# Attention over 1024 tokens in fp32: two of the eight key tiles of the probabilities are transposed by DMA as pairs of f16 values

## The chip, the cores and the metric

The kernel runs on all 8 cores of one Trainium2 chip, one image of the batch on each; the cores don't exchange data. The metric is the time of the slowest core in microseconds (us) of device time.

## What is computed

Two layers, each a group norm, an attention with 8 heads of 64 channels over the 32x32 = 1024 positions of an image with 512 channels, a projection and the addition of the input. Cut from the reference (first layer; the second is the same with other weights):

```python
xn = group_norm(x, norm_w, norm_b)                       # 32 groups of 16 channels
qkv = jnp.einsum('oc,bchw->bohw', qkv_w, xn).reshape(B, 3 * C, T) + qkv_b[None, :, None]
q, k, v = jnp.split(qkv.reshape(B * heads, 3 * ch, T), 3, axis=1)
w = jnp.einsum('bct,bcs->bts', q * scale, k * scale)     # 1024 x 1024 per head
w = jax.nn.softmax(w.astype(jnp.float32), axis=-1)
a = jnp.einsum('bts,bcs->bct', w, v)
h = jnp.einsum('oc,bchw->bohw', proj_w, a.reshape(B, C, H, W)) + proj_b[None, :, None, None]
return x + h
```

All in fp32. The kernel keeps that precision by splitting each operand of a product into a high part and the rest, and adding up to three products (high by high, high by rest, rest by high).

## The kernel before

Every engine has its own instruction list, written out by hand, and the engines meet only through semaphores (`s_...`). A layer has a start (group norm, the first q/k projection, v), a main loop, and an end (projection of the output).

**The main loop** goes over g = 0 to 63 plus LAG = 3: a row tile g is 128 of the 1024 query positions of head g // 8. On TensorE (PE), pass g does: `transpose(g - 3)`, eight 128x128 blocks (one per key tile) of the normalised probabilities of tile g - 3 into the PSUM tile `ps_t`, four in each of its two banks; `scores(g)`, four matmuls of 512 columns into `ps_s`; three matmuls of a q/k projection of a coming head (`project_qk`, tile `ps_qk`); and for g mod 4 = 2 also `probs_v(k)`, k = (g - 6) // 4, which multiplies four row tiles (512 query columns) by v: eight matmuls of the high parts (`probs_t`, weights `v_view` with 128 columns: v high and v rest) and eight half-width ones (`probs_t_low`, weights `v_short` of 64 columns, in turn into the lower and the upper half of the partitions of `ps_pv`). A group of four passes thus repeats, 16 times in each layer.

The other engines, per row tile: VectorE (DVE) takes the row maximum (`row_max`, `neg_max`, 1024 columns), ScalarE (ACT) the exponential with its row sum (`exp`, tile `probs`, three buffers), DVE the reciprocal (`row_inverse`), GpSimd (POOL) the scaling (`normalise`, in place in `probs`). After the transposes ACT copies each bank as high part (`probs_high`, into `probs_t`) and DVE subtracts (`probs_low`, into `probs_t_low`). DVE's order in pass g is: `probs_low(g - 3)` twice, `out_sum` if g mod 4 = 0, `row_inverse(g - 1)`, `row_max(g)`. ACT's is: `probs_high(g - 3)` twice, `qk_high`, `exp(g - 1)`, `qk_out`, `copy_out`, `weight_high`, each of the last in the passes where it occurs; in passes with g mod 4 = 2 `exp(g)` follows in the same pass.

Once per group: `copy_out` (ACT) and `out_sum` (DVE) take `ps_pv` to `head_out`, and `split_out` (POOL, pass g mod 4 = 1) copies that (L363) and subtracts (L366). `qk_out`, `qk_high` (ACT) and `qk_low` (POOL, L350) split a projected piece of q/k into `qk_part`, and SyncE (SP) puts it with five DMAs into `k_lh` and `q_parts`. In 11 of the 16 groups of the first layer and 10 of the second (`SPLIT_AT`, always g mod 4 = 0) a weight tile is split too: `weight_high` on ACT, `weight_low` on POOL, after which SP reloads the buffer `raw` (`next_unit`).

What releases what, in the rows of this case: the transposes of a tile wait for `normalise` of it (`s_norm`) and, bank by bank, for `probs_low` of the tile before (`s_plow`); `scores(g)` wait for `exp(g - 2)`; `probs_v` waits for the high copies of its last row tile (`s_phigh`) and then for `s_plow`.

## Time and profile before

| | |
|---|---|
| time, median of 3 runs | 547.29 us (546.85 to 547.85) |
| the profiled execution's own time | 547.43 us |
| its span, first to last instruction, slowest core | 545.6 us |
| spans of the eight cores | 540.8 to 545.6 us |
| busy: PE, PE weight loads | 521.8, 405.8 us |
| busy: DVE, ACT, POOL | 397.7, 389.8, 305.5 us |
| DMA | 38.44 MB, mean 70 GB/s |

The time of the execution is the span and 1.8 us around it. Busy times are sums over the span. Matmuls are pipelined, so the busy time of one matmul reads longer than the spacing between two: in what follows a block's cost is read from the start of the block to the start of the next.

### The profile page before, as it was taken

Reading aid. Unit: us, or ns where it says so; the run is one execution under the profiler, and the core shown is the slowest. Engines: PE = TensorE matmul, PEld = TensorE weight load, DVE = VectorE, ACT = ScalarE, POOL = GpSimd, SP = SyncE. Lnnn points to the kernel's source line nnn. Section 1 sums busy time; section 2 is a strip of 40 time slices with the busy share of each in tenths; the row PEclk is TensorE's granted clock in tenths of the full one; section 3 lists DMA queues with packets and bytes.
Section 4 is the critical chain, followed back from the end, with each engine's and each line's share of the span. In section 5 each row is a group of like instructions: output and inputs, shape, how many; then the busy total and the mean of one; then the engine's idle time right before and its main releaser. Section 6 shows DMA issues by size and latency. Waiting matters only on the chain.

```text
span 545.6 us, 8062 instructions; the slowest of 8 cores (540.8 to 545.6 us)
## 1 busy us (share of the span) xinstructions
PE 521.8 (96%) x2848; PEld 405.8 (74%) x2848; DVE 397.7 (73%) x671; ACT 389.8 (71%) x689; POOL 305.5 (56%) x283
## 2 busy tenths in 40 slices
PE   1999999999999999999989999999999999999997
PEld 1777777777777777777668877777777777777775
DVE  3834888888888888887483378887788887778853
ACT  2366888788888888876224588888888888888730
POOL 1743656566666666655363154656666666655421
PEclk9999999999999999999999999999999999999999
DMA  7134423233333333300000823323333222222004
GB/s 221 40 86 128 106 46 85 63 80 86 87 81 82 81 79 78 77 1 1 0 2 6 207 59 78 76 60 79 77 78 79 58 59 59 58 59 58 2 5 150
DMA packets 21656, 38.44 MB, mean 70 GB/s; under 512 B 3440, under 2 KB 3568, under 8 KB 21616
## 3 DMA queue, kind: packets, MB, share of 16 engines
q1 hardware_dynamic: 21184, 37.50, 28.4%
q10 hardware_dynamic: 432, 0.42, 0.3%
q8 instruction: 23, 0.38, 0.3%
q14 instruction: 17, 0.14, 0.1%
HBM read 10.65 MB, written 2.10 MB: 23 GB/s over the span
## 4 chain that ended last, share of the span: by engine, by line
PE 70%; DVE 17%; ACT 6%; issue 3%; POOL 2%; DMA 1%; SPq 0%; POOLq 0%; ACTq 0%
PE ps_t L827 16%; PE ps_s L810 14%; PE ps_qk L747 11%; PE ps_pv L845 9%; DVE neg_max L623 6%; DVE probs_t_low L635 6%; PE ps_s L890 5%; PE ps_pv L851 5%; PE ps_s L758 4%; PE ps_s L786 3%; ACT probs L455 3%; DVE head_out L648 2%; ACT probs_t L466 2%; DMA xin<-x 1%; PE ps_qk L786 1%
## 5 line engine op out<-in xcount | busy, mean ns | idle before, releaser
L344 POOL TENSOR_SCALAR probs<-probs,row_inv 128x1024 f32<-128x1024 f32 x128 | 143.8, 1124 | 150.4 <-DVE row_inv L629 143.1
L455 ACT ACTIVATE probs<-ps_s,neg_max 128x1024 f32<-128x1024 f32 x128 | 143.7, 1122 | 50.0 <-DVE neg_max L623 48.9
L635 DVE TENSOR_TENSOR probs_t_low<-ps_t,probs_t 128x512 f16<-128x512 f32 x256 | 164.1, 683 | 15.2 <-ACT probs_t L466 13.8
L466 ACT ACTIVATE probs_t<-ps_t 128x512 fp32r<-128x512 f32 x256 | 139.2, 596 | 26.6 <-PE ps_t L827 26.6
L623 DVE TENSOR_REDUCE neg_max<-ps_s 128x1 f32<-128x1024 f32 x128 | 154.4, 1206 | 0.0
L810 PE MATMUL ps_s<-k_lh,q_parts 128*128 128x512 f32 x512 | 149.4, 413 | 0.0
L827 PEld LDWEIGHTS ps_t<-cst,probs 128*128 128x128 f32 x1024 | 113.6, 140 | 41.6 <-issue 20.2
L827 PE MATMUL ps_t<-cst,probs 128*128 128x128 f32 x1024 | 138.9, 277 | 3.1 <-DVE probs_t_low L635 2.3
L810 PEld LDWEIGHTS ps_s<-k_lh,q_parts 128*128 128x128 f32 x512 | 86.9, 189 | 11.6 <-ACT probs L455 0.7
L747 PE MATMUL ps_qk<-xn,wqk 128*128 128x512 f32 x336 | 94.9, 393 | 0.0
L747 PEld LDWEIGHTS ps_qk<-xn,wqk 128*128 128x128 f32 x336 | 62.9, 188 | 15.0 <-ACT qk_full L430 0.7
L629 DVE RECIPROCAL row_inv<-row_sum 128x1 f32<-128x1 f32 x128 | 20.7, 162 | 67.9 <-ACT probs L455 64.4
L845 PE MATMUL ps_pv<-probs_t,va 128*128 128x512 f32 x256 | 63.4, 390 | 0.0
L845 PEld LDWEIGHTS ps_pv<-probs_t,va 128*128 128x128 f32 x256 | 48.0, 188 | 10.7
L350 POOL TENSOR_TENSOR qk_part<-qk_full,qk_part 128x512 fp32r<-128x512 f32 x32 | 41.0, 1280 | 21.8 <-ACT qk_part L441 19.9
L366 POOL TENSOR_TENSOR va<-head_out,va 64x512 fp32r<-64x512 f32 x32 | 41.1, 1283 | 2.7
L890 PE MATMUL ps_s<-va,wvp 128*128 128x512 f32 x150 | 38.3, 401 | 1.4 <-POOL va L366 1.1
L399 ACT ACTIVATE xn<-xin,g_shift,g_scale 128x512 fp32r<-128x512 f32 x16 | 12.3, 810 | 30.6 <-DVE g_shift L562 30.6
L890 PEld LDWEIGHTS ps_s<-va,wvp 128*128 128x128 f32 x150 | 27.0, 188 | 9.0 <-POOL va L366 1.9
L851 PE MATMUL ps_pv<-probs_t_low,v_short 128*64 128x512 f16 x256 | 33.7, 385 | 0.0
L363 POOL TENSOR_SCALAR va<-head_out 64x512 fp32r<-64x512 f32 x32 | 19.7, 617 | 17.7 <-DVE head_out L648 15.1
L616 DVE TENSOR_TENSOR va<-ps_s,va 128x512 fp32r<-128x512 f32 x16 | 11.1, 692 | 25.0 <-ACT va L447 25.0
(58 smaller groups left out, 417.3 us busy)
## 6 DMA issues: line engine op xcount, KB each, us to landing
k_lh<-qk_part SPq DMA_DIRECT2D x64, 128.0 KB, 2.3
q_parts<-qk_part SPq DMA_DIRECT2D x32, 256.0 KB, 3.1
q_parts<-qk_part SPq DMA_DIRECT2D x64, 128.0 KB, 3.1
raw<-weights SPq DMA_DIRECT2D x31, 256.0 KB, 2.7
out<-xin SPq DMA_DIRECT2D x8, 256.0 KB, 2.1
xin<-x SPq DMA_DIRECT2D x3, 512.0 KB, 12.5
xin<-x SPq DMA_DIRECT2D x2, 256.0 KB, 5.7
raw<-weights ACTq DMA_DIRECT2D x1, 256.0 KB, 9.1
```

The source lines that it names most:

```text
L344: nc.gpsimd.tensor_scalar(probs[:, s, :], probs[:, s, :], row_inv[:, g % 4:g % 4 + 1], PROB_SCALE, ALU.mult, ALU.mult).then_inc(s_norm, 1)
L366: nc.gpsimd.tensor_tensor(a_view[r, h // 2, 1, cols], head_out[r, :], a_view[r, h // 2, 0, cols].bitcast(F32), ALU.subtract).then_inc(s_o, 1)
L455: nc.scalar.activation(probs[:, g % LAG, :].rearrange("p (b n) -> p b n", b=2), ps_s[:, b:b + 2, :], ACT.Exp, bias=neg_max[:, g % 4:g % 4 ...
L466: nc.scalar.activation(probs_t[:, 4 * b:4 * b + 4, q:q + P], ps_t[:, b, :].rearrange("p (k q) -> p k q", k=4), ACT.Copy).then_inc(s_phigh, 1)
L623: nc.vector.reduce_max(neg_max[:, g % 4:g % 4 + 1], ps_s[:, b:b + 2, :], AX.XY, negate=True).then_inc(s_max, 1)
L635: nc.vector.tensor_tensor(probs_t_low[:, 4 * b:4 * b + 4, q:q + P], ps_t[:, b, :].rearrange("p (k q) -> p k q", k=4), probs_t[:, 4 * b:4 * ...
L747: last = nc.tensor.matmul(ps_qk[:, :], wqk[:, h % 2, w, P * (j % CT):P * (j % CT) + P], xn[:, v, j % CT, HALF * k:HALF * k + HALF], start= ...
L810: last = nc.tensor.matmul(ps_s[:, b + k, :], q_parts[:, w, s, P * qt:P * qt + P], k_lh[:, s, HALF * k:HALF * k + HALF], start=w == 0, stop ...
L827: last = nc.tensor.transpose(ps_t[:, b, P * k:P * k + P], probs[:, g % LAG, P * c:P * c + P], ident)
L845: nc.tensor.matmul(ps_pv[:, :], v_view[:, h, kt, :], probs_t[:, kt, :], start=kt == 0, stop=False)
L851: last = nc.tensor.matmul(ps_pv[r, :], v_short[:, h, kt, :], probs_t_low[:, kt, :], start=False, stop=kt >= QT - 2)
L890: mm = nc.tensor.matmul(bank, wvp[:, o, w, P * ct:P * ct + P], a_view[:, ct, v, HALF * k:HALF * k + HALF], start=i in firsts, stop=i in lasts)
```

## The change

KD = 2 of the eight key tiles (columns 0 to 255 of `probs`) are no longer transposed by TensorE.

- POOL, after `normalise(g - 1)`, splits these 256 columns into an f16 value and an f16 rest (`split_pair`, tile `pair`, three buffers).
- SP issues one transposing DMA per row tile (`flip_pair`, 128x512 f16, 128 KB), which writes four 128x128 blocks into `pair_t`. In SP's order the q/k puts of a pass with g mod 4 = 1 and a weight reload stand ahead of that pass's flip.
- `transpose` does six blocks (three per bank); `probs_high` and `probs_low` go over 384 columns per bank, not 512.
- `probs_v` does six full-width products from `probs_t`, waits for the four flips (`s_pair`), does two from `pair_t` (weights `v_two`, bf16: v and its second part), then ten half-width ones in place of eight.
- v of the two tiles is cut into three bf16 parts (`v_one`, `v_minus_one`, `v_next`, `v_last`) at the start of each layer; `exp(0)` waits for the last of them, as the rest is kept in a buffer of `probs`.
- `exp(g)` waits for `split_pair(g - 3)`, which still reads the buffer.
- `weight_low` of the main loop moves from POOL to DVE, to the end of the same pass; the copy of `split_out` moves from POOL to ACT (`out_high`), after `exp(g - 1)` and ahead of `weight_high`.

```diff
+KD = 2
+KP = QT - KD
+KB = KP // 2
+CD = P * KD
...
+        pair = sb("pair", [P, LAG, 2, CD], F16)
+        pair_t = sb("pair_t", [P, 2, 2 * KD, HALF], F16)
+        v_two = sb("v_two", [P, HEADS, KD, P], BF16)
+        v_third = sb("v_third", [P, HEADS, KD, CH], BF16)
...
+            def flip_pair(n, g):
+                sp.wait_ge(s_ptwo, G * n + g + 1)
+                k, q = g // 4, P * (g % 4)
+                if NG * n + k >= 2:
+                    sp.wait_ge(s_pv, NG * n + k - 1)
+                sp.dma_start_transpose(pair_t[:, k % 2, :, q:q + P],
+                                       pair[:, g % LAG, :, :].rearrange("p w n -> p (w n)")).then_inc(s_pair[g % 4], 16)
             for n in range(N):
                 put_qk(n, 0, 0)
                 for i in range(RAW):
                     next_unit(n, i)
                 put_qk(n, 0, 1)
                 next_unit(n, RAW)
-                for i in range(2, 2 * HEADS):
-                    put_qk(n, i // 2, i % 2)
-                    if 4 * i - 4 in SPLIT_AT:
-                        after = SPLIT_AT[4 * i - 4] + RAW
+                for g in range(G):
+                    i = g // 4 + 2
+                    if g % 4 == 1 and i < 2 * HEADS:
+                        put_qk(n, i // 2, i % 2)
+                    if g in SPLIT_AT:
+                        after = SPLIT_AT[g] + RAW
                         if n < N - 1 or after < FIRST_NEXT:
                             next_unit(n, after)
+                    flip_pair(n, g)
...
+                def split_pair(g):
+                    s, before = g % LAG, G * n + g - LAG
+                    pool.wait_ge(s_norm, G * n + g + 1)
+                    if before >= 0:
+                        pool.wait_ge(s_pair[before % 4], 16 * (before // 4 + 1))
+                    nc.gpsimd.tensor_scalar(pair[:, s, 0, :], probs[:, s, 0:CD], 1.0, 1.0, ALU.mult,
+                                            ALU.mult).then_inc(s_pone, 1)
+                    pool.wait_ge(s_pone, G * n + g + 1)
+                    nc.gpsimd.tensor_tensor(pair[:, s, 1, :], probs[:, s, 0:CD], pair[:, s, 0, :],
+                                            ALU.subtract).then_inc(s_ptwo, 1)
...
+                def v_last(t):
+                    pool.wait_ge(s_vtwo, KD * n + t + 1)
+                    nc.gpsimd.tensor_tensor(v_third[:, :, t, :], v_rest[:, t, :].rearrange("p (h c) -> p h c", h=HEADS),
+                                            v_two[:, :, t, CH:P], ALU.subtract).then_inc(s_vthird, 1)
...
-                    pool.wait_ge(s_osum, NG * n + k + 1)
-                    nc.gpsimd.tensor_scalar(a_view[r, h // 2, 0, cols], head_out[r, :], 1.0, 1.0,
-                                            ALU.mult, ALU.mult).then_inc(s_ohigh, 1)
...
+                v_last(0)
+                v_last(1)
...
                         normalise(g - 1)
+                        split_pair(g - 1)
                     if g in SPLIT_OUT_AT:
-                        split_out(SPLIT_OUT_AT[g], s_norm, G * n + g)
-                    if g in SPLIT_AT and (n < N - 1 or SPLIT_AT[g] < FIRST_NEXT):
-                        weight_low(n, SPLIT_AT[g])
-                split_out(NG - 1, s_norm, G * n + G)
+                        split_out(SPLIT_OUT_AT[g], s_ptwo, G * n + g)
+                split_out(NG - 1, s_ptwo, G * n + G)
...
+                    if g == 0:
+                        act.wait_ge(s_vthird, KD * (n + 1))
+                    if g >= LAG:
+                        act.wait_ge(s_ptwo, G * n + g - LAG + 1)
...
-                    nc.scalar.activation(probs_t[:, 4 * b:4 * b + 4, q:q + P],
-                                         ps_t[:, b, :].rearrange("p (k q) -> p k q", k=4), ACT.Copy).then_inc(s_phigh, 1)
+                    nc.scalar.activation(probs_t[:, KB * b:KB * b + KB, q:q + P],
+                                         ps_t[:, b, 0:P * KB].rearrange("p (k q) -> p k q", k=KB),
+                                         ACT.Copy).then_inc(s_phigh, 1)
...
+                def out_high(k):
+                    h = k // 2
+                    r = slice(CH * (h % 2), CH * (h % 2) + CH)
+                    act.wait_ge(s_osum, NG * n + k + 1)
+                    nc.scalar.activation(a_view[r, h // 2, 0, HALF * (k % 2):HALF * (k % 2) + HALF], head_out[r, :],
+                                         ACT.Copy).then_inc(s_ohigh, 1)
...
+                    if g in SUM_AT:
+                        out_high(SUM_AT[g])
...
-                    nc.vector.tensor_tensor(probs_t_low[:, 4 * b:4 * b + 4, q:q + P],
-                                            ps_t[:, b, :].rearrange("p (k q) -> p k q", k=4),
-                                            probs_t[:, 4 * b:4 * b + 4, q:q + P].bitcast(F32),
+                    nc.vector.tensor_tensor(probs_t_low[:, KB * b:KB * b + KB, q:q + P],
+                                            ps_t[:, b, 0:P * KB].rearrange("p (k q) -> p k q", k=KB),
+                                            probs_t[:, KB * b:KB * b + KB, q:q + P].bitcast(F32),
                                             ALU.subtract).then_inc(s_plow, 1)
...
+                def weight_low(i):
+                    dve.wait_ge(s_whigh, units_done(n, i))
+                    if i == 1:
+                        dve.wait_ge(s_wlow, units_done(n, 0))
+                    parts = unit_parts(i)
+                    nc.vector.tensor_tensor(parts[:, 1, :], raw[:, i % RAW, :], parts[:, 0, :].bitcast(F32),
+                                            ALU.subtract).then_inc(s_wlow, 1)
...
+                    if g in SPLIT_AT and (n < N - 1 or SPLIT_AT[g] < FIRST_NEXT):
+                        weight_low(SPLIT_AT[g])
...
-                        for k in range(4):
-                            c = 4 * b + k
+                        for k in range(KB):
+                            c = KD + KB * b + k
...
-                        for kt in range(4 * b, 4 * b + 4):
+                        for kt in range(KB * b, KB * b + KB):
...
+                    for j in range(4):
+                        pe.wait_ge(s_pair[j], 16 * (NG * n + k + 1))
+                    for kt in range(KD):
+                        nc.tensor.matmul(ps_pv[:, :], v_two[:, h, kt, :], pair_t[:, k % 2, kt, :], start=False, stop=False)
                     pe.wait_ge(s_plow, 2 * G * n + 8 * k + 8)
-                    for kt in range(QT):
+                    for kt in range(KP):
                         r = slice(CH * (kt % 2), CH * (kt % 2) + CH)
-                        last = nc.tensor.matmul(ps_pv[r, :], v_short[:, h, kt, :], probs_t_low[:, kt, :], start=False,
-                                                stop=kt >= QT - 2)
+                        nc.tensor.matmul(ps_pv[r, :], v_short[:, h, kt, :], probs_t_low[:, kt, :], start=False, stop=False)
+                    for kt in range(KD):
+                        nc.tensor.matmul(ps_pv[0:CH, :], v_third[:, h, kt, :], pair_t[:, k % 2, kt, :], start=False,
+                                         stop=kt == KD - 1)
+                        last = nc.tensor.matmul(ps_pv[CH:P, :], v_two[:, h, kt, 0:CH], pair_t[:, k % 2, KD + kt, :],
+                                                start=False, stop=kt == KD - 1)
                     last.then_inc(s_pv, 1)
```

On SP, from one reload in the main loop to the next, where two groups in a row have one. Before (raw are the weight buffers, the others the puts of q and k):

```order
L264 DMA raw<-weights 128x512
L254 DMA k_lh<-qk_part 64x512 x2
L258 DMA q_parts<-qk_part 64x2x512
L258 DMA q_parts<-qk_part 64x512 x2
L264 DMA raw<-weights 128x512
```

With the change, the same stretch:

```order
L280 DMA raw<-weights 128x512
L305 DMA_TRANSPOSE pair_t<-pair 128x4x128
L270 DMA k_lh<-qk_part 64x512 x2
L274 DMA q_parts<-qk_part 64x2x512
L274 DMA q_parts<-qk_part 64x512 x2
L305 DMA_TRANSPOSE pair_t<-pair 128x4x128 x3
L280 DMA raw<-weights 128x512
```

Four flips stand in each group: that of tile g mod 4 = 3 directly ahead of the reload, that of tile 0 behind it, those of tiles 1 to 3 behind the puts.

On POOL, from a weight split of the main loop to the q/k split of the next group. Before:

```order
L328 TENSOR_TENSOR wqk<-raw,wqk 128x512
L344 TENSOR_SCALAR probs<-probs,row_inv 128x1024
L363 TENSOR_SCALAR va<-head_out 64x512
L366 TENSOR_TENSOR va<-head_out,va 64x512
L350 TENSOR_TENSOR qk_part<-qk_full,qk_part 128x512
```

With the change:

```order
L375 TENSOR_SCALAR probs<-probs,row_inv 128x1024
L387 TENSOR_SCALAR pair<-probs 128x256
L390 TENSOR_TENSOR pair<-probs,pair 128x256
L415 TENSOR_TENSOR va<-head_out,va 64x512
L402 TENSOR_TENSOR qk_part<-qk_full,qk_part 128x512
```

The weight split and the copy of `head_out` are gone, and each scaling is followed by the two operations of `split_pair`.

On DVE, the pass g mod 4 = 0 of a group with a weight split and the pass after it. Before (L635 is `probs_low`, L648 `out_sum`, L623 `row_max`):

```order
L635 TENSOR_TENSOR probs_t_low<-ps_t,probs_t 128x4x128 x2
L648 SCALAR_TENSOR_TENSOR head_out<-ps_pv,head_half 64x512
L629 RECIPROCAL row_inv<-row_sum 128x1
L623 TENSOR_REDUCE neg_max<-ps_s 128x1
L635 TENSOR_TENSOR probs_t_low<-ps_t,probs_t 128x4x128 x2
```

With the change:

```order
L731 TENSOR_TENSOR probs_t_low<-ps_t,probs_t 128x3x128 x2
L754 SCALAR_TENSOR_TENSOR head_out<-ps_pv,head_half 64x512
L725 RECIPROCAL row_inv<-row_sum 128x1
L719 TENSOR_REDUCE neg_max<-ps_s 128x1
L743 TENSOR_TENSOR wqk<-raw,wqk 128x512
L731 TENSOR_TENSOR probs_t_low<-ps_t,probs_t 128x3x128 x2
```

The weight split stands between the maximum and the next `probs_low`.

## Rows read from the trace of the kernel before

**Rows 1.** The page, part 1: busy us, share of the span, instructions.
```profile
PE 521.8 (96%) x2848; PEld 405.8 (74%) x2848; DVE 397.7 (73%) x671; ACT 389.8 (71%) x689; POOL 305.5 (56%) x283
```

**Rows 2.** Timeline of TensorE: start us, us, engine, line, operation [idle before it, releaser].
```profile
66.70 1.09 PE L827 MATMUL ps_t<-cst,probs 128*128 128x128 f32 x8
...
114.26 1.16 PE L827 MATMUL ps_t<-cst,probs 128*128 128x128 f32 x8 [0.19 <-DVE probs_t_low L635]
...
119.78 1.09 PE L827 MATMUL ps_t<-cst,probs 128*128 128x128 f32 x8
120.63 1.17 PE L810 MATMUL ps_s<-k_lh,q_parts 128*128 128x512 f32 x4
121.65 0.85 PE L747 MATMUL ps_qk<-xn,wqk 128*128 128x512 f32 x3
122.33 1.03 PE L827 MATMUL ps_t<-cst,probs 128*128 128x128 f32 x8
...
127.41 1.17 PE L827 MATMUL ps_t<-cst,probs 128*128 128x128 f32 x8
...
130.03 1.97 PE L845 MATMUL ps_pv<-probs_t,va 128*128 128x512 f32 x8
131.93 1.05 PE L851 MATMUL ps_pv<-probs_t_low,v_short 128*64 128x512 f16 x8
132.92 1.09 PE L827 MATMUL ps_t<-cst,probs 128*128 128x128 f32 x8
```

**Rows 3.** Timeline of ScalarE, the same group.
```profile
120.49 1.08 ACT L466 ACTIVATE probs_t<-ps_t 128x512 fp32r<-128x512 f32 x2
...
124.08 1.12 ACT L455 ACTIVATE probs<-ps_s,neg_max 128x1024 f32<-128x1024 f32 x1
...
125.19 0.62 ACT L407 ACTIVATE wvp<-raw 128x512 fp32r<-128x512 f32 x1
125.71 1.07 ACT L466 ACTIVATE probs_t<-ps_t 128x512 fp32r<-128x512 f32 x2
126.70 1.12 ACT L455 ACTIVATE probs<-ps_s,neg_max 128x1024 f32<-128x1024 f32 x1
```

**Rows 4.** Timeline of VectorE, the same group.
```profile
121.11 1.29 DVE L635 TENSOR_TENSOR probs_t_low<-ps_t,probs_t 128x512 f16<-128x512 f32 x2 [0.33 <-ACT probs_t L466]
122.32 1.22 DVE L623 TENSOR_REDUCE neg_max<-ps_s 128x1 f32<-128x1024 f32 x1
123.60 1.29 DVE L635 TENSOR_TENSOR probs_t_low<-ps_t,probs_t 128x512 f16<-128x512 f32 x2
124.80 0.67 DVE L648 SCALAR_TENSOR_TENSOR head_out<-ps_pv,head_half 64x512 f32<-64x512 f32 x1
...
125.47 1.20 DVE L623 TENSOR_REDUCE neg_max<-ps_s 128x1 f32<-128x1024 f32 x1
126.59 1.27 DVE L635 TENSOR_TENSOR probs_t_low<-ps_t,probs_t 128x512 f16<-128x512 f32 x2
```

**Rows 5.** Timeline of both layers' starts: gn_apply on POOL, gn_low on VectorE.
```profile
28.18 2.03 POOL L321 TENSOR_SCALAR probs<-xin,g_scale,g_shift 128x512 f32<-128x512 f32 x2 [0.55 <-DVE g_shift L562]
29.03 0.69 DVE L571 TENSOR_TENSOR xn<-probs,xn 128x512 fp32r<-128x512 f32 x1 [0.96 <-POOL probs L321]
...
276.91 1.51 POOL L321 TENSOR_SCALAR probs<-xin,g_scale,g_shift 128x512 f32<-128x512 f32 x2 [0.57 <-DVE g_shift L562]
```

**Rows 6.** The page, part 5, POOL: count | busy us, mean ns | idle before.
```profile
L344 POOL TENSOR_SCALAR probs<-probs,row_inv 128x1024 f32<-128x1024 f32 x128 | 143.8, 1124 | 150.4 <-DVE row_inv L629 143.1
...
L366 POOL TENSOR_TENSOR va<-head_out,va 64x512 fp32r<-64x512 f32 x32 | 41.1, 1283 | 2.7
...
L363 POOL TENSOR_SCALAR va<-head_out 64x512 fp32r<-64x512 f32 x32 | 19.7, 617 | 17.7 <-DVE head_out L648 15.1
```

**Rows 7.** The page, part 6: DMA issues, KB each, median us to landing.
```profile
k_lh<-qk_part SPq DMA_DIRECT2D x64, 128.0 KB, 2.3
...
q_parts<-qk_part SPq DMA_DIRECT2D x64, 128.0 KB, 3.1
```

69 lines of the change are left out of this document (51 added, 18 removed).

## Prediction

> **What bounds the kernel now.** I read the page first. TensorE is busy 521.8 us of a span of 545.6 [rows 1], so the end is set by TensorE, unless another engine makes it wait; a 96% share can hide waits that are short and regular. So I then read the timeline of each engine through one group of four row tiles in the first layer. I name the four passes of the main loop by g mod 4: I3, I0, I1, I2, beginning with I3, where the run of transposes follows probs_v; tile (3) is one with index 3 mod 4, and so on.
>
> TensorE's order repeats exactly: transposes, scores, a piece of q/k projection, and in I2 probs_v. From the transposes at 66.70 to those at 119.78 are four groups, 53.08 us, so 13.27 each; the group from 119.78 to 132.92 takes 13.14 [rows 2]. The longer ones have a row like that at 114.26, where the transposes of I2 wait for VectorE's probs_t_low [rows 2]. 32 groups are 425 of 547 us, and what a group costs decides the case.
>
> In the same group ScalarE and VectorE [rows 3, 4] form a ring that is about as long as TensorE's work. Copy of the transposes (120.49), subtraction (121.11), row maximum (122.32), subtraction of the next tile (123.60), out_sum (124.80), reciprocal, maximum (125.47), subtraction (126.59), and its first half releases the transposes of I2 at 127.41. The other two groups of the four take (53.08 - 2 x 13.14)/2 = 13.40: there VectorE is 0.26 us late (they belong to the odd heads, where out_sum writes the other half of the partitions). So a shorter TensorE alone would not bring all of its gain: three engines are tied within 0.3 us.
>
> **The change part by part, per group.**
>
> *TensorE.* A block of 8 transposes takes 1.03 us, of which the last takes about 0.28 [rows 2]: 0.109 apiece at their spacing. Two fewer in each of four blocks: 8 x 0.109 = -0.87. The eight full-width products stay eight (six from probs_t, two from the DMA's tile). The half-width ones become ten: eight go from 131.93 to 132.92, 0.123 apiece, so +0.25. The sum is 13.14 - 0.62 = 12.52. The four extra waits cost nothing if the data is there; one more gap between blocks would be at most 0.1.
>
> *ScalarE.* Copies of three tiles for four. An exponential of 1024 columns takes 1.12, a pair of copies of 512 takes 1.08 [rows 3]: 128 columns are at most 0.14, I take 0.13, so -0.27 per pair and -1.07 per group. out_high is new: 0.52 at the cadence of weight_high (125.19 to 125.71) [rows 3]. It waits for out_sum, and behind it stand weight_high, the next copies and the next exponential.
>
> *VectorE.* The same -0.27 per pair. weight_low is new in 21 of 32 groups (11 reload splits in the first layer, 10 in the second), 0.69 by gn_low, which has the same shape and both inputs in SBUF [rows 5].
>
> *The ring with the new durations*, from the start of the transposes of I3: first copy 0.6, subtraction 1.1, maximum 2.0, subtraction 3.3, out_sum 4.3, exponential of (3) 3.7 to 4.8, reciprocal 4.96, maximum 5.04, subtraction of (1) 6.2, first half ready for the transposes of I2 at 6.9. TensorE arrives at 2.33 + 2.29 + 2.33 = 6.95. So a group without a reload is TensorE's own 12.5; its odd heads are 0.1 to 0.2 later, say 12.7 with the extra gap. In a group with a reload, out_high runs from 5.0, weight_high from 5.5 to 6.2, weight_low from 6.2 to 6.9, and only then the subtraction: transposes at 6.9 + 0.82 - 0.13 = 7.6, and with 0.8 + 1.0 + 0.7 + 1.9 + 1.2 behind them [rows 2] the group ends at 13.2, in odd heads 13.3 to 13.4. So the reload groups, two thirds of all, gain nothing: 13.3 against 13.27. The weight split was hidden on GpSimd, and on VectorE it stands in the ring.
>
> *GpSimd.* Two operations per tile on 256 columns. No row has these shapes. The convert: 0.62 for 512 columns of the same operation, so 0.31 to 0.62, taken 0.36. The subtraction: 1.28 for 512 columns, so 0.64 if it goes by columns, 1.28 if it doesn't; taken 0.70, as the scaling of 1024 columns takes 1.12 against 0.62 for 512, so these operations go mostly by columns [rows 6]. Per tile 1.12 + 0.36 + 0.70 with three gaps of 0.09 is 2.46; four of them, one subtraction of out and one of q/k at 1.37 are 12.6. That is what TensorE needs: GpSimd would be full as well, although the copy of out and weight_low (taken off it) are left out of this sum already. The new wait of an exponential for the split three tiles before is covered: the exponential of (1) starts near 9.8, the split of (2) is done near 5.4.
>
> Where VectorE reads two SBUF inputs GpSimd stands still: the pair of gn_apply takes 1.51 us at 276.91 and 2.03 at 28.18, with one gn_low of 0.69 beside it [rows 5]. So each weight_low on VectorE adds 0.5 to GpSimd: 13.1 in a reload group. (The Trainium skill, "Advanced Engine Details and Errata", GPSIMD Details, names this conflict, for VectorE instructions with two SBUF inputs. By it the moved split comes back as a wait of GpSimd; the rows agree.)
>
> *SyncE and the DMAs.* 128 transposing DMAs of 128 KB. The chain to probs_v: scaling of (3) from 5.2 to 6.3, split done 7.55, issue 7.65. TensorE wants the tile after six products of probs_v, at 9.35 + 1.44 = 10.8: 3.2 us are left. In a reload group it is issued at 8.2 and wanted at 11.5: 3.3 left. No row has such a DMA. The nearest, from SBUF to SBUF with 128 KB, take 2.3 (k_lh) and 3.1 (q_parts) from issue to landing [rows 7]; the transposing one writes in small pieces, so I take the upper, 3.1, which just fits. (The Trainium skill, "DMA: Bandwidth & Descriptors", Latency and other measured facts, gives 261 GB/s for a transposing DMA with a strided middle dimension; an estimate by it is 0.5 us for the bytes, on top of the fixed part.) In the queue a flip stands behind the puts of its pass, and qk_low comes some 0.4 later than now; the first scores of a head may wait 0.3 for k_lh, in some 5 groups that have no slack: 1.5 us in all.
>
> *Ends.* At the start of each layer two v tiles go through four more small steps, and the first exponential waits for the last of them. They run beside the 48 matmuls of project_v, some 11 us of TensorE (48 at 0.23, the spacing of scores), and a tile's four steps are some 3.2 us in a row (0.6, 0.7, 0.6, 1.3): nothing. The last three blocks of transposes of each layer save 0.2 each: -1.2.
>
> *Sum.* 21 x (13.3 - 13.27) = +0.6; 10 x (12.8 - 13.27) = -4.7, with 12.8 for the odd heads, the gap and GpSimd; ends -1.2; k_lh +1.5. That is -4, against the profiled execution's 547.43 (its span 545.6 and 1.8 around it), which stands 0.14 over the median of 547.29. So 543.
>
> **The rivals.**
> - *Forecast, faster, 0.45:* as above. With both bounds good (a put never late, weight_low mostly beside other work) 10 x 0.8 + 21 x 0.3 = 14 less: 533.
> - *The transposing DMA lands late, slower, 0.27.* Place: the wait for s_pair ahead of the two full-width products from pair_t. The margin is 3.2, and all engines are tied to the same ring, so every further us costs about 31. Break-even at 3.2 + 4/31, some 3.35 us. At 4.0: 31 x 0.75 = 23 more, 566. For it: the nearest row with strided parts already takes 3.1, and the four DMAs of a group share the DMA engines with puts of 768 KB. Against it: the flip of (3) is issued when no put is under way.
> - *GpSimd becomes the bound, slower, 0.14.* If its subtraction takes 0.95 in place of 0.70, GpSimd's group is 13.6, and with weight_low beside it 14.1: 10 x 0.3 + 21 x 0.8 = 20 more than now, 567; at 0.80 it is about even. For it: no slack is left by the sum above. Against it: the scaling goes by columns.
> - *The ring takes the whole gain, no change, 0.14.* If out_high and the waits hold up ScalarE in the even groups too, all groups stay at 13.2 to 13.3: 547, within 0.2% of before (1.1 us, about what a measurement of this kernel can tell from no change).
>
> **How the numbers follow.** The likeliest case gives 543, its own range being 533 to 546. The slower cases hold 0.41 and reach far; to leave out no more than 2 in 10 the range goes to 566, where the landing is 4.0 us. Faster by over 0.2% 0.46, within it 0.12, slower 0.42.
>
> **What would show it.** Blocks of six transposes 0.22 us shorter, half-width products at 1.23 us. Groups in two sizes, 12.5 to 12.8 without a weight_low on VectorE and about 13.3 with one. GpSimd with almost no idle time in the middle of a layer. Issue to landing of pair_t at most 3.2 us and no idle time of TensorE ahead of the bf16 products. The forecast is wrong if the landing is longer, if GpSimd's two operations together take over 1.2 us, or if reload groups are as short as the others.

## The result and the profile after

The changed kernel takes 545.55 us (median of 18 runs) against 547.14 for the kernel before in the same comparison: ratio 0.9971, 95% interval 0.9963 to 0.9979. It is faster by 0.29%, 1.6 us, where 4.1 us were forecast (547.14 to 543). The profiled run took 544.47, its slowest core 542.5. One execution of each kernel, at 592 and 603 us, had the cores of one die at a lower clock and is left out of the ratio.

The page of the changed kernel, core 4 (the slowest): part 1 first (busy us, share, instructions), then rows of part 5 (busy us, mean ns | idle before) and of part 6.

```profile
PE 504.6 (93%) x2656; PEld 374.7 (69%) x2656; DVE 382.7 (71%) x692; ACT 382.5 (70%) x721; POOL 407.8 (75%) x490
...
L375 POOL TENSOR_SCALAR probs<-probs,row_inv 128x1024 f32<-128x1024 f32 x128 | 144.3, 1127 | 34.6 <-DVE row_inv L725 25.8
...
L731 DVE TENSOR_TENSOR probs_t_low<-ps_t,probs_t 128x384 f16<-128x384 f32 x256 | 130.2, 550 | 17.8 <-ACT probs_t L537 15.1
L537 ACT ACTIVATE probs_t<-ps_t 128x384 fp32r<-128x384 f32 x256 | 111.2, 488 | 26.4 <-PE ps_t L937 25.3
...
L390 POOL TENSOR_TENSOR pair<-probs,pair 128x256 f16<-128x256 f32 x128 | 86.5, 676 | 10.7
...
L387 POOL TENSOR_SCALAR pair<-probs 128x256 f16<-128x256 f32 x128 | 58.9, 460 | 11.2
...
k_lh<-qk_part SPq DMA_DIRECT2D x64, 128.0 KB, 2.3
...
pair_t<-pair SPq DMA_TRANSPOSE x128, 2.5
```

TensorE lost 17 us of busy time [rows 1], and only 1.6 arrived at the end: the rest is waiting. GpSimd gained 102 us and its idle time ahead of the scaling fell from 150.4 [rows 6] to 34.6.

What TensorE waits for in the changed kernel (the view of waits, core 4: us in total, times, longest):

```profile
PE ps_t L937 <- DVE probs_t_low L731: 10.9, 20, 1.1
...
PE ps_s L920 <- issue: 4.0, 13, 0.6
...
PE ps_pv L961 <- DMA pair_t<-pair: 1.6, 2, 1.2
```

The first row is mostly the wait behind weight_low (e5_early below takes it from 10.9 to 1.9), the second the first scores of a head, whose k_lh has not landed (shown by e8_order below), the third a late flip.

The group that answers to [rows 2 to 4], with a reload, on TensorE, VectorE and GpSimd (timelines of core 4):

```profile
118.97 0.87 PE L937 MATMUL ps_t<-cst,probs 128*128 128x128 f32 x6
...
126.62 0.92 PE L937 MATMUL ps_t<-cst,probs 128*128 128x128 f32 x6 [0.27 <-DVE probs_t_low L731]
...
130.38 0.61 PE L961 MATMUL ps_pv<-pair_t,v_two 128*128 128x512 f16 x2
130.91 0.84 PE L967 MATMUL ps_pv<-probs_t_low,v_short 128*64 128x512 f16 x6
...
132.12 0.66 PE L937 MATMUL ps_t<-cst,probs 128*128 128x128 f32 x4
```
```profile
124.03 1.21 DVE L719 TENSOR_REDUCE neg_max<-ps_s 128x1 f32<-128x1024 f32 x1
125.17 0.84 DVE L743 TENSOR_TENSOR wvp<-raw,wvp 128x512 fp32r<-128x512 f32 x1
125.93 1.01 DVE L731 TENSOR_TENSOR probs_t_low<-ps_t,probs_t 128x384 f16<-128x384 f32 x2
```
```profile
124.35 1.12 POOL L375 TENSOR_SCALAR probs<-probs,row_inv 128x1024 f32<-128x1024 f32 x1
125.56 0.71 POOL L387 TENSOR_SCALAR pair<-probs 128x256 f16<-128x256 f32 x1
126.36 0.68 POOL L390 TENSOR_TENSOR pair<-probs,pair 128x256 f16<-128x256 f32 x1
127.28 1.13 POOL L375 TENSOR_SCALAR probs<-probs,row_inv 128x1024 f32<-128x1024 f32 x1 [0.24 <-DVE row_inv L725]
```

The ten half-width products go from 130.91 to 132.12, 1.21 us. weight_low stands between the row maximum and the next subtraction, the transposes wait for that subtraction, and the group has 13.15 us against 13.14 before. The convert on GpSimd, 0.41 elsewhere, takes 0.71 beside weight_low.

To see where the gain went I cut each core's timeline at six marks (first product of project_v of either layer; first and last block of transposes that follows probs_v in either layer). Between the first and the last such block of a layer lie 14 whole groups. Means over 8 cores, us:

| stretch | before | after | difference |
|---|---|---|---|
| start to project_v | 34.54 | 34.58 | 0.0 |
| to the first group | 31.04 | 32.03 | +1.0 |
| 14 groups, first layer | 183.94 | 181.79 | -2.15 |
| last group to project_v of the second layer | 48.49 | 48.74 | +0.25 |
| to the first group | 30.84 | 32.11 | +1.27 |
| 14 groups, second layer | 183.94 | 182.16 | -1.8 |
| to the end | 30.42 | 29.60 | -0.8 |

The groups and the end bring 4.75 us, somewhat more than was forecast for everything. The starts of the two layers and the stretch between them take 2.5 back. (Of the second start's 1.27, 0.1 is a flip that lands late on one core.)

At the start, TensorE and VectorE of the changed kernel (core 4):

```profile
59.79 0.84 PE L857 MATMUL ps_qk<-xn,wqk 128*128 128x512 f32 x3
61.65 0.92 PE L937 MATMUL ps_t<-cst,probs 128*128 128x128 f32 x6 [1.01 <-DVE probs_t_low L731]
```
```profile
58.82 1.20 DVE L719 TENSOR_REDUCE neg_max<-ps_s 128x1 f32<-128x1024 f32 x1
59.94 1.09 DVE L743 TENSOR_TENSOR wqk<-raw,wqk 128x512 fp32r<-128x512 f32 x1
60.95 1.01 DVE L731 TENSOR_TENSOR probs_t_low<-ps_t,probs_t 128x384 f16<-128x384 f32 x2
```

The first weight_low of the layer, in pass 4, has 1.09 us here, and TensorE waits 1.01 for what stands behind it.

Between the layers two cores of the same execution differ. Core 4, then core 6:

```profile
280.80 0.48 PE L836 MATMUL ps_pv<-g_spread,cst 128*128 128x1 f32 x2 [1.06 <-DVE g_spread L632]
281.15 2.91 PE L896 MATMUL ps_s<-wvp,xn 128*128 128x512 f32 x6
```
```profile
281.21 0.38 PE L836 MATMUL ps_pv<-g_spread,cst 128*128 128x1 f32 x2 [1.05 <-DVE g_spread L632]
281.46 1.64 PE L896 MATMUL ps_s<-wvp,xn 128*128 128x512 f32 x6
```

Six products take 2.91 us on core 4 and 1.64 on core 6: after the idle stretch core 4 runs at the lower of the two clock levels for a few us (mean granted clock 0.52 from 281.0 to 284.5 us, against 1.00 on core 6 from 281.2 to 284.5). The stretch is 48.9 to 49.0 us on the seven cores with a mean granted clock of 0.996 to 0.997, and 47.34 on core 6 with 1.000. In the execution before, two cores had it (49.7 against 48.1), now seven. On the mean core that is 5/8 x 1.6 = +1.0, which hides the -0.75 that the shorter transposes bring in this stretch (48.1 to 47.34 on cores without the drop). One pair of executions is a small sample: over the 17 executions behind the ratio, 98 of 136 cores of the changed kernel have a mean granted clock of 0.997 or less, and 63 of 352 of the kernel before in the comparisons of the experiments. By these shares it is 0.54 x 1.6 = +0.9.

### The profile page after: what moved, and what is told of

Its sections match the earlier page's. It is cut to its first block, busy times and chain, and to the rows that moved or that the text cites. A ratio compares the mean times of both kernels' runs of the same rounds, so it can differ in the third digit from the quotient of the medians.

```text
span 542.5 us, 8506 instructions; the slowest of 8 cores (538.8 to 542.5 us)
## 1 busy us (share of the span) xinstructions
PE 504.6 (93%) x2656; PEld 374.7 (69%) x2656; DVE 382.7 (71%) x692; ACT 382.5 (70%) x721; POOL 407.8 (75%) x490
## 3 DMA queue, kind: packets, MB, share of 16 engines
q1 hardware_dynamic: 90816, 54.29, 49.8%
## 4 chain that ended last, share of the span: by engine, by line
PE 48%; POOL 23%; DVE 13%; ACT 7%; issue 5%; DMA 2%; POOLq 0%; SPq 0%; ACTq 0%
POOL probs L375 8%; PE ps_s L920 8%; PE ps_t L937 8%; PE ps_qk L857 6%; PE ps_s L1010 5%; POOL pair L390 5%; PE ps_pv L956 5%; PE ps_s L868 4%; DVE probs_t_low L731 4%; PE ps_s L896 3%; POOL pair L387 3%; DVE neg_max L719 3%; PE ps_pv L967 3%; ACT probs L526 3%; POOL va L415 3%
## 5 line engine op out<-in xcount | busy, mean ns | idle before, releaser
L375 POOL TENSOR_SCALAR probs<-probs,row_inv 128x1024 f32<-128x1024 f32 x128 | 144.3, 1127 | 34.6 <-DVE row_inv L725 25.8
L731 DVE TENSOR_TENSOR probs_t_low<-ps_t,probs_t 128x384 f16<-128x384 f32 x256 | 130.2, 550 | 17.8 <-ACT probs_t L537 15.1
L537 ACT ACTIVATE probs_t<-ps_t 128x384 fp32r<-128x384 f32 x256 | 111.2, 488 | 26.4 <-PE ps_t L937 25.3
L937 PE MATMUL ps_t<-cst,probs 128*128 128x128 f32 x768 | 109.5, 278 | 11.9 <-DVE probs_t_low L731 10.9
L937 PEld LDWEIGHTS ps_t<-cst,probs 128*128 128x128 f32 x768 | 86.2, 140 | 48.1 <-issue 31.9
L390 POOL TENSOR_TENSOR pair<-probs,pair 128x256 f16<-128x256 f32 x128 | 86.5, 676 | 10.7
L387 POOL TENSOR_SCALAR pair<-probs 128x256 f16<-128x256 f32 x128 | 58.9, 460 | 11.2
L956 PE MATMUL ps_pv<-probs_t,va 128*128 128x512 f32 x192 | 49.1, 391 | 0.0
L956 PEld LDWEIGHTS ps_pv<-probs_t,va 128*128 128x128 f32 x192 | 35.9, 188 | 8.5 <-issue 0.6
L548 ACT ACTIVATE head_half<-ps_pv,par 64x512 f32<-64x512 f32 x32 | 22.0, 687 | 9.8 <-PE ps_pv L971 9.1
```

Source lines behind the costliest of these rows:

```text
L375: nc.gpsimd.tensor_scalar(probs[:, s, :], probs[:, s, :], row_inv[:, g % 4:g % 4 + 1], PROB_SCALE, ALU.mult, ALU.mult).then_inc(s_norm, 1)
L387: nc.gpsimd.tensor_scalar(pair[:, s, 0, :], probs[:, s, 0:CD], 1.0, 1.0, ALU.mult, ALU.mult).then_inc(s_pone, 1)
L390: nc.gpsimd.tensor_tensor(pair[:, s, 1, :], probs[:, s, 0:CD], pair[:, s, 0, :], ALU.subtract).then_inc(s_ptwo, 1)
L537: nc.scalar.activation(probs_t[:, KB * b:KB * b + KB, q:q + P], ps_t[:, b, 0:P * KB].rearrange("p (k q) -> p k q", k=KB), ACT.Copy).then_i ...
L731: nc.vector.tensor_tensor(probs_t_low[:, KB * b:KB * b + KB, q:q + P], ps_t[:, b, 0:P * KB].rearrange("p (k q) -> p k q", k=KB), probs_t[: ...
L937: last = nc.tensor.transpose(ps_t[:, b, P * k:P * k + P], probs[:, g % LAG, P * c:P * c + P], ident)
```

## Experiments

Each is compared with the kernel before on its own chip; in brackets stand the ratio to it and its 95% interval. All but e11_before_low start from the changed kernel. Gains over the changed kernel are differences of the medians; by the ratios they come out up to 0.8 us larger (e5_early 4.0 for 3.7, e9_both 7.9 for 7.1).

**The weight splits elsewhere, first try.** Three edits make e1_slack; in e2_ramp they hold for the split of pass 4 alone.

```diff
+SPLIT_AT = {g + 2: i for g, i in SPLIT_AT.items()}
...
+                    if g in SPLIT_AT and (n < N - 1 or SPLIT_AT[g] < FIRST_NEXT):
+                        weight_high(n, SPLIT_AT[g])
                     if exp_early(g):
                         exp(g)
...
+                    if g in SPLIT_AT and (n < N - 1 or SPLIT_AT[g] < FIRST_NEXT):
+                        weight_low(SPLIT_AT[g])
                     if exp_early(g):
                         row_inverse(g)
```

> The 21 weight splits of the main loops stand two passes later (I2 in place of I0), with the copy by ScalarE ahead of its early exponential and weight_low on VectorE ahead of the reciprocal, where both engines are idle for 1.3 to 1.4 us in every group of the changed kernel. Theory A (weight_low holds the ring of the three engines): the groups with a reload fall from 13.17 us to the 12.7 of those without, 21 x 0.45 = 9.5 us, and the start of each layer falls by 1.0, in all 545.5 - 11 = 534. Theory B (GpSimd is full: 12.7 us of its own per group and 0.3 where weight_low stands beside it, wherever that is): the groups with a reload fall only to 13.05, 21 x 0.12 = 2.5 us, and with the starts it is 541. Theory C (late landings of pair_t and late q/k puts set the time, not the order of the splits): 545 to 546.

> Only the first weight split of each layer is moved, from pass 4 to the idle stretch of pass 6; the other 19 stay. In the changed kernel the stretch from project_v to the first transposes behind probs_v is 1.18 us longer than before in each layer, and the transposes at 61.65 wait 1.01 for the subtraction behind that weight_low. Theory A (weight_low is the cause of the slower start): 2 x 1.0 = 2 us less, 543.5. Rival (GpSimd's two new operations per tile, or the longer way of the v tiles, make the start slower): 545.5, unchanged, and the stretch stays at 32.0 us.

Measured: 612.8 us (ratio 1.119, 1.116 to 1.122) and 556.5 (1.0166, 1.0149 to 1.0184). None of the theories foresaw it. The view of waits of e1_slack says why:

```profile
PE ps_qk L858 <- DVE wqk L744: 52.0, 12, 4.8
```

Pass 8h - 10 is where project_qk begins to use the weights of head h. Two passes later is too late, and the runs say nothing on the theories. (In e2_ramp the same wait is there twice, 8.3 us on core 2. The loss is more than the wait, 67 us for 52 and 11 for 8.3: behind these waits, of up to 4.6 us here, TensorE runs at the lower clock level, with a mean granted clock of 0.50 from 70 to 75 us on that core, as shown in more detail under e8_order.) What they give is a bound: the splits have slack of less than two passes behind them.

**The splits two passes earlier.** The same edits with `g - 2`.

> The splits stand two passes earlier than in the changed kernel (I2 again, in the idle stretch of ScalarE and VectorE, but four passes ahead of the place in e1_slack, where project_qk of the same pass needed the result and TensorE waited 52.0 us for it in 12 waits). All keys of SPLIT_AT are lowered by 2. Theory A (weight_low in I0 holds the ring): groups with a reload 13.17 to 12.75, 21 x 0.42 = 9 us, and the two starts 1.0 each, 534.5. Theory B (GpSimd is full: 12.72 us of its own in a group, and 0.3 more wherever a weight_low runs beside it): these groups stay at 13.05, 21 x 0.12 = 2.5, and with the starts 541.

Measured: 541.8 (0.9898, 0.9881 to 0.9915), 3.7 us under the changed kernel. That is Theory B's number, but not its mechanism. The start falls by 0.5 (32.0 to 31.5 where no flip is late). The groups with a reload don't stay at 13.05 for GpSimd: they go to 12.4 to 12.8 where no other wait comes, and elsewhere a new wait takes part of it. TensorE's waits in e5_early, core 0:

```profile
PE ps_s L921 <- issue: 8.4, 14, 1.0
...
PE ps_t L938 <- DVE probs_t_low L732: 1.9, 2, 0.9
```

The wait for VectorE fell from 10.9 to 1.9 us, the one for k_lh rose from 3.8 to 8.4 (core 0 each). The two waits of 0.9 that are left stand in the starts: weight_low is now in pass 2, ahead of the first probs_low, and holds the transposes of pass 4. So the starts give back only 0.5 each.

**GpSimd's subtraction of out behind qk_low.**

```diff
-SPLIT_OUT_AT = {4 * k + (9 if k < NG - 2 else 8): k for k in range(NG - 1)}
+SPLIT_OUT_AT = {4 * k + (10 if k < NG - 2 else 8): k for k in range(NG - 1)}
```

> GpSimd's subtraction of out stands one pass later, behind qk_low, which so ends 1.3 us earlier. Theory D (q/k puts come late because GpSimd is full, and the first scores of a head wait 0.2 to 0.6 for k_lh at 13 of 14 heads, 4.0 us in all): those waits go, and the time falls by 2 to 4 us, 541.5 to 543.5. Rival (the groups with these waits are bound by GpSimd or by the ring anyway, so the wait only stands in for another): within 0.5 us of 545.5, and the waits are found at another place.

Measured: 544.7 (0.9955, 0.9939 to 0.9970), 0.9 less, with intervals that overlap. e3_outlate, core 0:

```profile
PE ps_t L937 <- DVE probs_t_low L731: 13.7, 22, 1.1
...
PE ps_s L920 <- issue: 0.9, 3, 0.5
```

The wait for k_lh is gone and the wait for VectorE has taken its place: the rival is right as long as weight_low stands in the ring.

**Both.**

> Both edits that were found to shorten something: weight splits two passes earlier (e5_early, 541.8, where the wait of the first scores of a head rose from 3.8 to 8.4 us) and GpSimd's subtraction of out behind qk_low (e3_outlate, where that wait fell from 3.8 to 0.9 but the wait for VectorE rose from 11.0 to 13.7). Theory F (two holders stand side by side, VectorE's weight_low and the late qk_low, and each edit alone only hands the time to the other): with both, 6 to 8 us less than e5_early, 535. Rival (GpSimd's own work, 12.72 us in a group and 0.3 per weight_low, is the floor): the wait moves to GpSimd's scaling, the groups stay at 12.8, and it is 540 to 541.

Measured: 538.5 (0.9827, 0.9809 to 0.9845): 3.3 less than e5_early, between the two. e9_both, core 0:

```profile
PE ps_s L921 <- issue: 2.3, 4, 0.8
PE ps_t L938 <- DVE probs_t_low L732: 1.8, 2, 0.9
```

Each edit alone gained 3.7 and 0.9, both together 7.1. 14 groups now have 178.2 us on the mean core (before 183.9, after 182.0), those in the middle of a layer mostly 12.5 to 13.0. The table of engines by stretch (TensorE, its weight loads, VectorE, ScalarE, GpSimd; 120 us in the first layer) shows the changed kernel, core 4, and then e9_both, core 0:

```profile
80.00:200.00 120.00, 114.93 (x640) 84.75 (x640) 93.57 (x164) 98.96 (x193) 106.29 (x128) 1.00 0.62 117
```
```profile
80.00:200.00 120.00, 118.75 (x656) 86.57 (x654) 98.68 (x169) 102.41 (x196) 109.01 (x132) 1.00 0.61 122
```

TensorE is busy 99% of it now. GpSimd's 109 us in 132 instructions have some 0.08 between each two, so it is full as well: its own work is 12.6 per group (four times 2.47, and twice 1.36) and 0.3 or more beside a weight_low. Both are at their limit, and no run separates which of the two is the floor.

**One part of the change undone.** In e6_low_back weight_low of the main loops is GpSimd's again; in e7_high_back weight_low stays on VectorE, and only the copy of out is GpSimd's again.

> One part of the change undone: weight_low of the main loops is GpSimd's again, at 1.28 us and in its old place. Theory B (GpSimd full) says that a group with a reload then takes 12.72 + 1.36 = 14.1, 21 x 0.9 = 19 us more, 564. Rival (the ring of TensorE, ScalarE and VectorE holds these groups at 13.17 and GpSimd has room): the groups fall to 12.8, 537.

> One part of the change undone: the copy of out (out_high) is GpSimd's again, ahead of its subtraction, and ScalarE has 0.6 us less in every group. Theory B (GpSimd full): groups without a reload 12.72 + 0.71 = 13.4, with one 13.75, in all 10 x 0.6 + 21 x 0.6 = 18 us more, 563. Rival (out_high on ScalarE holds the ring): the groups with a reload fall by up to 0.4, 537 to 541.

Measured: 559.2 (1.0219, 1.0190 to 1.0249) and 556.8 (1.0176, 1.0151 to 1.0201). Groups with a weight split in e6_low_back take 13.1 to 13.5 and 14.1 to 14.2 in turn, so Theory B's 14.1 holds for about half of them; most groups of e7_high_back take 13.6. GpSimd cannot carry either beside the two new operations per tile; both moves were needed, the first worth 13.6 us and the second 11.2.

**One part alone, on the kernel before.** Only weight_low moves.

```diff
+                    if g in SPLIT_AT and (n < N - 1 or SPLIT_AT[g] < FIRST_NEXT):
+                        weight_low(SPLIT_AT[g])
                     if g == PARTIAL_AT:
```

> One part of the change alone, on the kernel before: weight_low of the main loops moves from GpSimd to VectorE, in the same pass; no tile goes by DMA, out_high stays on GpSimd. Theory A (weight_low stands in the ring of the three engines, whose time is that of TensorE in the kernel before): 21 groups of 13.27 become 13.9, and the starts 1.0 longer, 13 to 15 us more, 561. Rival (VectorE has room for it, being busy under 80% of the time, and the slower starts are due to the tiles by DMA): within 2 us of 547.

Measured: 560.3 (1.0235, 1.0221 to 1.0249), +13.0 as Theory A said. Groups with a reload rise from 13.13 and 13.40 to 13.77 and 14.03, by 0.63 each; the starts by 0.6 and 0.7 (31.64, 31.51), not 1.0. That is for weight_low alone, 1.3 of the 2.3 us that the change adds at the two starts.

The timelines show where the rest is. The block that comes late is the transposes of pass 6. In the first layer of the changed kernel it is the row at 61.65 above; on core 3 of the kernel before, and then on core 3 of e6_low_back:

```profile
61.23 1.10 PE L827 MATMUL ps_t<-cst,probs 128*128 128x128 f32 x8
```
```profile
59.60 0.92 PE L935 MATMUL ps_t<-cst,probs 128*128 128x128 f32 x6
...
61.97 0.96 PE L855 MATMUL ps_qk<-xn,wqk 128*128 128x512 f32 x3 [0.41 <-POOL wqk L359]
```

Counted from the first product of project_v, that is 26.57 us in the changed kernel, 25.57 before and 25.57 in e6_low_back (in the second layer 26.54, 25.40 and 25.42); e11_before_low has 26.11 and 25.96. So GpSimd's two operations per tile don't delay this block by themselves: with weight_low taken off VectorE it is in its old place. weight_low on VectorE delays it by 1.0 and 1.1 in the changed kernel, where it takes 1.09 us in the first layer, and by 0.55 in the kernel before. Another 0.2 per start is the first probs_v, which takes 3.1 us in place of 2.9 for its two more half-width products, while the transposes saved ahead of it give only 0.2, as TensorE waits there. What e6_low_back saves ahead of the block it mostly loses behind it: its starts are 31.85 us, for TensorE then waits 0.41 for GpSimd's weight_low.

**SyncE's order.**

```diff
                 for g in range(G):
+                    flip_pair(n, g)
                     i = g // 4 + 2
                     if g % 4 == 1 and i < 2 * HEADS:
                         put_qk(n, i // 2, i % 2)
...
-                    flip_pair(n, g)
```

> SyncE's order alone: the flip of a row tile is issued ahead of the q/k puts and of the weight reload of its pass. Theory D (puts of q/k data are late; in the changed order they stand ahead of the flip): the five DMAs of a put now stand behind a flip of 1.2 to 2.2 us of issue, the waits for k_lh (4.0 us in 13 places) grow by 1 us each where a head begins, up to 7 + 7 us more, 550 to 558. Rival (the flip ahead frees pair sooner and the puts have slack, as splits bound the pass): within 1 us of 545.5.

Measured: 616.0 (1.126, 1.125 to 1.128), 70 us more, far beyond both. e8_order, core 0:

```profile
PE ps_s L920 <- issue: 50.0, 14, 4.4
```

I had counted only the flip's issue of 1.2 us. What counts is what the flip waits for: its split, which GpSimd makes behind qk_low: scaling 1.13, convert 0.41, subtraction 0.68 and the gaps, 2.4 us. With the issue that is 3.6 later for k_lh, and 14 x 3.6 = 50. It also shows that "issue" in this row is the wait for the puts. The other 20 us go with the clock. Behind such a wait, on core 4:

```profile
134.98 2.04 PE L920 MATMUL ps_s<-k_lh,q_parts 128*128 128x512 f32 x4 [4.47 <-issue]
136.83 1.48 PE L857 MATMUL ps_qk<-xn,wqk 128*128 128x512 f32 x3
138.11 1.48 PE L937 MATMUL ps_t<-cst,probs 128*128 128x128 f32 x6
```

From 135 to 140 us the granted clock is 0.50, the lower level, and the scores take 1.85 us to the next block in place of 1.01. The four blocks from 134.98 to 140.92 take 5.94 us, where they take 3.3 at the upper level (scores 1.01, q/k 0.69, transposes 0.57, scores 1.01); 1.4 us for each of the 14 waits would make the 20, an estimate that I didn't sum over all of them. The mean granted clock of the whole run is 0.95 to 0.96 on every core, against 0.996 to 1.000 in the changed kernel.

**Without the transposing DMAs.** The flips and all waits for them are left out, pair_t holds a constant.

```diff
-                    flip_pair(n, g)
...
-                    for j in range(4):
-
-                        pe.wait_ge(s_pair[j], 16 * (NG * n + k + 1))
```

> No transposing DMA is issued and nothing waits for one; pair_t is filled once with a constant, so the part of probs times v that two of eight key tiles give is left out. All work of the engines stays. Theory E (the DMAs cost: late landings on single cores, puts behind them in SyncE's queue, the 48.95 us stretch between the layers): the time falls by 3 to 5 us, 541 to 542.5, the slowest core comes within 0.5 us of the others. Rival (the engines' own order sets the time: GpSimd full, weight_low in the ring): it falls by under 1 us, 544.5 to 545.5, and the group intervals stay at 12.7 and 13.2.

Measured: 544.3 (0.9949, 0.9934 to 0.9964), 1.3 less. The groups keep their sizes (12.44, 13.3, 12.8, 13.3, 13.2, 13.0, 13.25), so the rival is right on what sets them. But all cores are alike now: 181.4 and 180.7 for the 14 groups of each layer against 181.8 and 182.2. The flips so cost the mean core 1.9 us in the groups, of which 1.2 stand in the trace as TensorE's waits for pair_t, and the cores unequally (a group of 13.2 becomes 13.8, or the last one of 11.9 becomes 13.2). The end of this kernel was 0.75 longer, which I did not follow up, so the gain in time understates that.

**Why some flips are late.** The reload is issued behind the flip of I3, in e13_reload on the changed kernel, in e14_best on the best order.

> The changed kernel with each weight reload issued three flips later: behind the flip of the same group on which probs_v waits (I3), in place of ahead of the flip of I0. Theory H (the late landings of pair_t, for which TensorE waits 0.3 to 2.8 us per core at one to three places, come from the reload of 256 KB that shares the DMA engines with the flips): these waits go, the spread of the cores shrinks, and the time is 0.5 to 1 less than 545.5. Rival (something else at those places of the program delays a flip): they stay, in number and size, and the time is within 0.4 of 545.5.

Measured: 546.3 (0.9966, 0.9955 to 0.9978), no difference. TensorE's wait for pair_t is 1.2 us on the mean core, as in the changed kernel (1.3). Theory H falls there. TensorE's waits for late flips come at the same few places on several cores of one execution (in the changed kernel near 157 us on three cores, 420 on three, 510 on seven, and in e13_reload at the same places); why stays open.

**The clock between the layers.**

```diff
                     project_parts(0, 0, 1)
+                    pad(2)
                     group_mean(n, 2)
+                    pad(4)
                     group_spread(n, 2)
```

`pad` is that many products of 128x512 into a bank that the next products overwrite.

> The changed kernel with six products more, whose result nobody reads, in the two idle stretches (0.45 and 1.06 us) of TensorE between the layers. In its trace 7 of 8 cores fall to the lower clock level behind them, and their stretch from the last group of the first layer to project_v of the second is 48.95 against 47.34 us on the core that stays at the upper level. Theory G (the idle stretches bring the clock down, and it costs 1.6 us): all cores at 47.3 to 47.4 there, 544. Rival (the clock falls for another reason, or the slowest core is set by late landings): it falls all the same, or the time stays at 545.5; the products themselves add at most 0.2.

Measured: 544.3 (0.9944, 0.9928 to 0.9960), 1.2 less. The idle stretches are filled, and every core has 47.32 to 47.38 us where seven had 48.9 to 49.0 (rows of core 0):

```profile
281.11 1.18 PE L1038 MATMUL ps_s<-xn,wqk 128*128 128x512 f32 x4
282.32 0.38 PE L836 MATMUL ps_pv<-g_spread,cst 128*128 128x1 f32 x2
282.57 1.63 PE L896 MATMUL ps_s<-wvp,xn 128*128 128x512 f32 x6
```

Theory G holds: six products more, and 1.6 us less on each core that had fallen. Over all six executions 1 of 48 cores has a mean granted clock of 0.997 or less, where the changed kernel has 98 of 136.

Why the change makes the drop more frequent stays open, but the same count for the other runs narrows it: 39 of 48 cores without the flips (e4_noflip), 29 of 32 with weight_low back on GpSimd (e6_low_back) and 5 of 32 with weight_low alone moved (e11_before_low), so it is neither of these; but 8 of 24 with the copy of out back on GpSimd (e7_high_back). That points to the copy on ScalarE, or to what it shifts in time; no run takes it further.

**All together.**

> The edits of e9_both (weight splits two passes earlier, GpSimd's subtraction of out behind qk_low) and of e10_pad (six products in the idle stretches of TensorE between the layers) together. If they add up: 538.5 - 1.4 = 537.1, and all cores have 47.3 to 47.4 us from the last group of the first layer to project_v of the second. Rival (the slowest core is set by late landings, so the clock's part is hidden in their spread): 538 to 538.5.

> e12_best with each weight reload issued behind the flip that follows it (the one on which probs_v waits). In e9_both TensorE waits 0.5 to 5.1 us per core for late flips in one to four places. Theory H (the reload of 256 KB just ahead of that flip delays it): half or more of it goes, 535.5. Rival (another cause): as e12_best within 0.5 us.

Measured: 536.4 (0.9798, 0.9781 to 0.9815) and 535.9 (0.9786, 0.9766 to 0.9805). The gains add up. The two can't be told apart by time; the wait for pair_t is 2.8 us on the mean core of e12_best and 0.9 in e14_best, one execution each, so here Theory H isn't ruled out. Both beat the kernel before by 2.0 to 2.1%, 11 to 12 us, seven times what the change as made brings.

## Why the prediction was wrong

The direction was right, the size wrong: 1.6 us for 4.1. (The sum as written is +0.6 - 4.7 - 1.2 + 1.5 = -3.8, so 543.5 and not 543; that changes little.) On the mean core of the two traced executions, forecast and measured: groups -2.6 and -3.9, ends and the stretch between the layers without the clock -1.2 and -1.6, starts nothing and +2.3, clock nothing and +1.0. That is -3.8 against -2.2, and 1.6 on the time of the slowest core. So two terms put at nothing took back 3.3 us, and it is partly luck that the miss isn't larger, as the groups gave 1.3 more than forecast.

- **The step that failed: "Ends: ... nothing".** I costed the start of each layer at nothing, looking only at the v tiles beside project_v. They are hidden there (in the second layer the first transposes stand 17.25 us behind the first product of project_v in both kernels). But the first passes of the loop were not looked at: weight_low in pass 4 stands on the path to the first probs_v, as TensorE has no work in store there. +1.0 and +1.3 us: weight_low delays the transposes of pass 6 by 1.0 and 1.1, of which 0.55 each is there on the kernel before too (e11_before_low), and the longer probs_v adds 0.2. This is the largest term that was missed, 2.3 us where 2.5 are missing.
- **The clock, not in the sum.** The profiled core of before had the drop, and I took it as part of its 547.43. In the changed kernel most cores have it: +1.0 on the mean core of the traced pair, +0.9 by the counts over all executions, 1.2 on the time (e10_pad). Why the change makes it more frequent stays open: the idle stretches ahead of it are the same 0.45 and 1.05 us.
- **TensorE, ScalarE, VectorE durations.** Right: 1.21 for the ten half-width products (1.23 forecast), copies 488 and subtractions 550 ns, out_high 0.63 at 0.53 spacing. weight_low took 0.69 at best, 0.8 on average and 1.36 at most; it is longer where GpSimd is at work beside it.
- **The ring.** Groups with a reload: 13.15 on average on core 3 (forecast 13.3; before 13.22), so slightly better. Groups without, where no flip is late: 12.45 and 12.8 (forecast 12.5 to 12.8). The count was off: 5 of the 9 whole groups without a reload stand at the end of a layer, where a group had only 12.45 to 12.99 before and gains 0.2 to 0.4, not 0.47. On core 3 the nine gave 3.75, where ten were to give 4.7; the 19 with a reload gave 1.3, where +0.6 and k_lh's +1.5 were forecast. All in all the groups gave 3.9 on the mean core, 1.2 of waits for late flips already taken off, against 2.6: better than forecast.
- **k_lh.** 4.0 us in 13 waits, against 1.5 in 5. But they stand in groups that VectorE would hold anyway: taken away alone they give 0.9 (e3_outlate, intervals overlap), and only without weight_low in the ring 3.3 (e9_both against e5_early).
- **GpSimd.** Subtraction 676 ns (0.70 forecast), convert 404 (0.36), 460 on average. The stall beside weight_low is 0.3 (convert 0.41 to 0.71), not 0.5; in e9_both, where weight_low stands beside a scaling, it is 0.3 to 0.5 (1.12 becomes 1.44 to 1.62). (The Trainium skill, "Advanced Engine Details and Errata", GPSIMD Details, says that the two engines share a read and a write interface, with conflicts where VectorE has two SBUF inputs. By it a moved split is not free for GpSimd, and the trace agrees with 0.3 us per split.) VectorE pays as well, 0.69 to 1.09 for weight_low in pass 4, and the prediction had no term for that. The sum of 12.6 per group holds (four times 2.47, from one scaling to the next, and twice 1.36).
- **The transposing DMA.** 2.5 us to landing in the median, not 3.1, so in most groups nothing waits. What I didn't have is the tail: 4.8 to 5.1 us at most on each core, with waits in one to three groups per core. As the time is that of the slowest core, a few of these count.
- **SyncE's order.** The puts ahead of the flip were costed rightly as small, but I never said what the other order costs: 70 us, 50 of them waits.
- **Rivals.** Late DMA and GpSimd as the bound did not come as a slower kernel; each is there in a small form, 1 to 2 us of late flips, and a GpSimd that is full in the best order, as TensorE is.

## What to carry to other kernels

Read the first passes of a pipelined loop by themselves: work that is moved to another engine can hide in the middle of the loop and stand bare where no work is in store. When engines are tied within a few tenths of a us, take away one wait at a time and look where it reappears; here two edits gave 3.7 and 0.9 alone and 7.1 together. Put moved work where its new engine idles in every period (VectorE and ScalarE 1.3 us, waiting for each other), early enough for its reader: two passes too late cost 67 us, 52 of them waits.

## What the runs showed of the hardware

- After TensorE had idled 0.45 and then 1.05 us with two short products between, seven of eight cores ran for some us at the lower clock level, at a cost of 1.6 us each, and one did not; filling the stretches with six unused products kept all of them at the upper level. Behind waits of 3.4 to 4.5 us in e8_order and 4.6 in e2_ramp it ran at the lower level too, and the time grew by more than the waits (70 us for 50, 11 for 8.3).
- A transposing DMA of 128 KB from SBUF to SBUF, 16-bit data, lands in 2.5 us in the median, between the two plain ones of the same size (k_lh 2.3, q_parts 3.2), but holds SyncE's queue for 1.19 us where a k_lh put holds it for some 0.55. Its worst landing was 4.8 to 5.1 us on each core.
- The packets that the flips add (the queue's share of the 16 DMA engines went from 28.4% to 49.8%) left the plain DMAs nearly as they were: k_lh 2.3 us before and after, q_parts 3.1 and 3.2, raw 2.7 and 2.9.
